# Second pass of a similarity attention: three of seven divisions on GpSimd, five merged pieces in place of four

**Trace summary.** One profiled execution on the slowest core, in us unless ns is written; L12 is line 12 of the kernel. 1 busy time (PEld: TensorE's weight loads), 2 busy tenths in 40 slices (PEclk: granted clock), 3 DMA queues, 4 the chain that ended last, 5 costly groups with the idle time before them and its releaser, 6 DMA issues. The chain is left out here.

```text
span 11349.5 us, 116058 instructions
## 1 busy us (share of the span) xinstructions
PE 8869.8 (78%) x31896; PEld 4966.4 (44%) x31896; DVE 8277.9 (73%) x8821; ACT 4995.3 (44%) x9467; POOL 6259.3 (55%) x3784
## 2 busy tenths in 40 slices
PE   6777767777777777677777799898989796777777
PEld 2333333333333333333333799755454544444434
DVE  7999979999879999799998211162627273876867
ACT  4555535555445555355554010263545452333344
POOL 5999949999859999499998000101010101432523
PEclk8999989999989999899999899898988897666677
DMA  3333323333233333233332000273645444000000
GB/s 109 112 100 105 115 84 100 112 117 101 83 112 110 100 106 115 83 100 113 117 100 83 37 0 0 97 209 116 176 152 146 163 129 137 3 12 14 0 14 6
DMA packets 315716, 1045.97 MB, mean 92 GB/s; under 512 B 36709, under 2 KB 52397, under 8 KB 309942
## 3 DMA queue, kind: packets, MB, share of 16 engines
q1 hardware_dynamic: 315290, 1041.42, 29.3%
HBM read 835.63 MB, written 205.65 MB: 92 GB/s over the span
## 5 line engine op out<-in xcount | busy, mean ns | idle before, releaser
L832 POOL TENSOR_TENSOR sc_g<-sc_h,sc_cs 128x784 f32<-128x784 f32 x2048 | 3748.1, 1848 | 243.3 <-DVE sc_h L788 209.3
L611 PE MATMUL sc_ps_y<-sc_g,ident 128*128 128x392 f32 x8192 | 3306.5, 542 | 112.3 <-DVE y L761 103.5
L611 PEld LDWEIGHTS sc_ps_y<-sc_g,ident 128*128 128x128 f32 x8192 | 1590.7, 208 | 1336.6 <-issue 446.1
L788 DVE TENSOR_TENSOR_SCAN sc_h<-sc_a,sc_state,sc_slot 128x784 f32<-128x784 f32 x1152 | 2127.4, 1847 | 49.6 <-ACT sc_a L683 8.8
L825 POOL TENSOR_TENSOR sc_dbu<-sc_du,sc_bs 128x784 f32<-128x784 f32 x896 | 1664.2, 1857 | 92.6 <-DVE sc_du L751 92.6
L788 DVE TENSOR_TENSOR_SCAN sc_h<-sc_slot,sc_state,sc_dbu 128x784 f32<-128x784 f32 x896 | 1640.9, 1831 | 29.8 <-POOL sc_dbu L825 28.6
L602 PE MATMUL sc_slot<-sc_stk,w_sel 96*128 96x512 bf16 (+1 forms) x2304 | 615.5, 351 | 1236.3 <-DVE sc_h L788 1236.0
L683 ACT ACTIVATE sc_slot<-sc_delta,w_A 128x784 f32<-128x784 f32 x896 | 822.0, 917 | 1220.8 <-DVE sc_h L788 1218.8
L769 DVE TENSOR_TENSOR sc_slot<-sc_du,sc_slot 128x784 f32<-128x784 f32 x1152 | 1106.2, 960 | 129.5 <-PE sc_slot L602 129.4
L683 ACT ACTIVATE sc_a<-sc_delta,w_A 128x784 f32<-128x784 f32 x1152 | 1074.5, 936 | 6.1 <-DVE sc_h L788 3.0
L602 PEld LDWEIGHTS sc_slot<-sc_stk,w_sel 96*128 96x128 bf16 x2304 | 145.7, 98 | 1936.1 <-DVE sc_h L788 1802.7
(11 more groups left out here) (302 smaller groups left out, 12931.1 us busy)
## 6 DMA issues: line engine op xcount, KB each, us to landing
sc_cs<-scan_rows SPq DMA_DIRECT2D x1024, 392.0 KB, 3.7
sc_bs<-scan_rows SPq DMA_DIRECT2D x448, 392.0 KB, 4.7
similarities<-ra_grown SPq DMA_DIRECT2D x112, 784.0 KB, 4.6
rb_prob<-similarities SPq DMA_DIRECT2D x112, 784.0 KB, 5.3
similarities<-ra_grown SPq DMA_DIRECT2D x112, 588.0 KB, 5.0
rb_prob<-similarities SPq DMA_DIRECT2D x112, 588.0 KB, 4.9
ex_up<-in_w SPq DMA_DIRECT2D x16, 1024.0 KB, 9.7
ex_down<-in_w SPq DMA_DIRECT2D x16, 1024.0 KB, 7.4
```

The lines of the kernel that those rows point to most:

```text
L611: m = pe.matmul(ps_y[:, j, 0:HCH], w["ident"][:, :], g[:, i % GR, j * HCH:(j + 1) * HCH], start=(n == 0), stop=(n == NST - 1))
L788: dve.tensor_tensor_scan(h[:, i % HR, order], decays[:, order], inputs[:, order], state[:, k, s:s + 1], ALU.mult, ALU.add).then_inc(h_read ...
L832: pool.tensor_tensor(g[:, i % GR, :], h[:, i % HR, :], cs[:, n, :], ALU.mult).then_inc(g_ready, 1)
```

**Timings so far.**

| What | Value |
|---|---|
| median of three runs | 11330.66 us |
| profiled execution, own time | 11351.22 us |
| span of the profile | 11349.5 us |
| mean granted TensorE clock | 0.868 of full speed |
| second pass of the first image, 7449 to 7678 us: PE busy | 212.25 of 229 us, granted clock 0.96 |
| the same stretch: VectorE, ScalarE, GpSimd busy | 184.41, 132.15, 0.00 us |
| the same stretch: DMA | 62% of the 16 DMA engines' time, 172 GB/s |

**Reference program.**

```python
xn = x / jnp.maximum(jnp.linalg.norm(x, axis=-1, keepdims=True), 1e-12)
sim = jnp.einsum('bnd,bmd->bnm', xn, xn) / TEMP        # TEMP = 0.5
sim = jax.nn.softmax(sim, axis=-1)
sim = sim + jax.nn.softmax(sim, axis=-2)
x_neg = jnp.einsum('bnm,bmd->bnd', sim, x)
y = x - SCALE * x_neg                                  # SCALE = 0.1
```

**Patch.** Pieces 1, 3 and 5 are divided by GpSimd, which counts them on a semaphore of its own; VectorE divides pieces 0, 2, 4 and 6. Pieces 0 and 1 are kept apart, pieces 2 to 6 are merged. ScalarE waits for the one or the other semaphore, by piece.

```diff
--- before.py
+++ after.py
@@ -1026,8 +1026,9 @@
 def similarity_mix_stage(nc, xl, xl_turned, inv_row, e_dram, w):
 
     EVERY = 4
-    APART = 3
+    APART = 2
     MERGED = NSUB - APART
+    POOLED = (1, 3, 5)
     with ExitStack() as ctx:
         sb, ps, sem = opened(nc, ctx, "rb")
         val = sb("val", [BT, EVERY, P])
@@ -1041,6 +1042,8 @@
         loaded = [[sem(f"loaded{r}{g}") for g in range(2)] for r in range(EVERY)]
         val_ready, scaled_ready, p_ready = sem("val_ready"), sem("scaled_ready"), sem("p_ready")
         w_ready, m_ready, mixed, norm = sem("w_ready"), sem("m_ready"), sem("mixed"), sem("norm")
+        pool_p_ready = sem("pool_p_ready")
+        own = [c for c in range(NSUB) if c not in POOLED]
 
         def cut(i):
             return slice(i * SUB, (i + 1) * SUB)
@@ -1095,7 +1098,10 @@
 
                 def grow(k, r):
                     for c in range(NSUB):
-                        wait(act, p_ready, k * NSUB + c + 1)
+                        if c in POOLED:
+                            wait(act, pool_p_ready, k * len(POOLED) + POOLED.index(c) + 1)
+                        else:
+                            wait(act, p_ready, k * len(own) + own.index(c) + 1)
                         if c < APART:
                             wait(act, mixed, (k - 2) * NSUB + c + 1)
                         else:
@@ -1116,6 +1122,16 @@
                 grow(NBT - 1, (NBT - 1) % EVERY)
                 scale(NBT - 1, (NBT - 1) % EVERY)
 
+            @block.gpsimd
+            def _(pool):
+                def body(jj, r, j):
+                    for c in POOLED:
+                        for g, (lo, hi) in enumerate(GROUPS):
+                            if lo <= c < hi:
+                                pool.wait_ge(loaded[r][g], (jj + 1) * 16)
+                        pool.tensor_tensor(prob[:, r, cut(c)], prob[:, r, cut(c)], inv_row[:, cut(c)], ALU.mult).then_inc(pool_p_ready, 1)
+                fours(pool, body)
+
             @block.vector
             def _(dve):
                 def sums(k, r):
@@ -1141,7 +1157,9 @@
                         for g, (lo, hi) in enumerate(GROUPS):
                             if c == lo:
                                 dve.wait_ge(loaded[r][g], (jj + 1) * 16)
-                        dve.tensor_tensor(prob[:, r, cut(c)], prob[:, r, cut(c)], inv_row[:, cut(c)], ALU.mult).then_inc(p_ready, 1)
+                        if c in own:
+                            dve.tensor_tensor(prob[:, r, cut(c)], prob[:, r, cut(c)], inv_row[:, cut(c)],
+                                              ALU.mult).then_inc(p_ready, 1)
                 fours(dve, body)
                 for k in (NBT - 2, NBT - 1):
                     sums(k, k % EVERY)
```

**Estimate beforehand.** PE was taken to stay the limit in the second pass: 28 blocks x 4 images x 0.75 us = 84 us saved, less a little at each stage's start, giving 11250 us, range 11225 to 11295 us.

**Outcome.** New time over old: 1.0065, so slower.

The kernel with the change takes 11401.02 us (median of five runs, 11392.06 to 11423.3), against 11330.66 us before (median of five): a ratio of 1.0065 with a 95% interval of 1.0049 to 1.0082. It is slower by about 70 us where 80 us less were forecast. The profiled execution took 11392.06 us, its span is 11390.4 us.

What follows compares the result with a forecast made beforehand.

Steps and rivals of the forecast that it cites:

- PE sets the pace at 0.376 us an instruction; two fewer save 0.75 us a block.: Second pass: PE loses one product of 2 instructions a block, leaving 6.77 us; 84 us saved in all.
- VectorE stays below PE with about 6.2 us a block.: Second pass: with 3 divisions fewer and one merge more, VectorE needs 5.86 us, about 6.2 with the sums.
- The scan layer shows that the two engines do not disturb each other.: Scan layer: VectorE's 959 ns for 784 columns, no longer per column beside busy GpSimd, was evidence against interference.
- GpSimd's three pieces take 3.2 us and are hidden.: Second pass: 1.06 us estimated per 448-column piece, 3.2 us for three; ScalarE needs them one block later.
- The strongest way to a slower kernel: GpSimd and VectorE get in each other's way on operands that both read from SBUF.: Second pass: VectorE stands still for GpSimd's 3.2 us; block about 9.4 us, kernel about 11540 us; chance of slower 0.10.

**Why the prediction was wrong.**

The prediction said 80 us less; the kernel is 70 us slower (ratio 1.0065). The main cause is that GpSimd's products and VectorE's operations on two SBUF inputs hold each other up: one waits until the other is done. With the three full products on GpSimd the merges (`grown` times the inverse sum, plus `prob`) last 1022 ns and VectorE's divisions (`prob` times `inv_row`) 830 ns on average in 90 us of the stage, where they took 677 and 618 ns before. With VectorE's second operand read from PSUM, all else as in the change, they last 675 and 616 ns: the kernel then takes 11230.52 us, 0.9911 of before. With GpSimd's product cut to one column it takes 11237.69 us, 0.9918 of before. Over the four images of the change each of GpSimd's 336 products holds exactly one VectorE operation. It does not matter whether the two read the same tile: 201 of the held ones are merges, which read neither `inv_row` nor the piece that GpSimd divides.

**PE sets the pace at 0.376 us an instruction; two fewer save 0.75 us a block.** This held as arithmetic. With the holding taken away a block takes 6.76 us (6.77 forecast), and the stage takes 86.1 us less over the four images (84 forecast).

**VectorE stays below PE with about 6.2 us a block.** This is the step that failed. It added up lengths measured while GpSimd had no work in the stage. In the change the waits add 5 x (1.022 - 0.677) + 4 x (0.830 - 0.618) = 2.6 us to a block. VectorE's own work from start to start I estimate at 5.6 us: with five merges and all seven divisions on VectorE a block took 7.22 us, and a division is followed by the next operation after 0.54 us, so three fewer leave 5.6. The sum, 8.2 us, comes to about 0.1 us below the 8.30 us seen between PE's blocks, against 7.52 before. VectorE, busy 58.76 of 60 us, became the limit, and PE waits for its merges.

**The scan layer shows that the two engines do not disturb each other.** In the scan layer, an earlier stage of the same kernel, a VectorE operation of 959 ns on 784 columns, with GpSimd at work beside it, is no longer per column than those of this stage. This argument let the failed step pass, and it did not look at where the operands lie. The operation reads `prep`, which the kernel allocates in PSUM (`prep = ps("prep", ...)`), and `decay` in SBUF: one input in SBUF. It could not show what happens with two. With VectorE's second operand moved to PSUM this stage has one SBUF input as well, and the holding is gone. The Trainium skill, page "SBUF — State Buffer", section "Who interferes with whom", says that a VectorE instruction with two SBUF inputs contends with a GpSimd instruction that reads SBUF; its "Summary: rules for kernel authors" adds that the one issued second blocks until the first has finished. The traces here agree: 1.55 us in place of 0.62 to 0.68 for the held operation, and 0.62 to 0.68 again with one SBUF input.

**GpSimd's three pieces take 3.2 us and are hidden.** Scaling 784 columns down gave 1.06 us a piece; undisturbed it is 1.142 us, and 1.449 us in the change. Hidden they were, as far as ScalarE goes: it waited for them 12 times in the whole kernel, 3.2 us in all. What they cost was not their length in the chain but the operations that they held.

**The strongest way to a slower kernel: GpSimd and VectorE get in each other's way on operands that both read from SBUF.** This was the right mechanism, with a chance of 0.10 for a slower kernel. Its size, 9.4 us a block and 11540 us, was too much: it took VectorE's work by lengths (6.2 us) rather than from start to start (5.6 us), and counted all of GpSimd's 3.2 us as standstill, where 2.6 us were measured.

The split into two apart and five merged is not to blame: with all divisions left on VectorE the kernel takes 11263.3 us, 0.9933 of before, VectorE setting a block of 7.22 us. One piece given to GpSimd uses that gain up (11320.1 us, 0.9999), and three make the loss. With three pieces on GpSimd but the old split the kernel stays as it was (11333.44 us, 1.0002), since PE still needs 7.52 us a block and VectorE's held work, 7.28 us in its shortest blocks, just fits below it. Of the 2.6 us of waits a block about 1.7 fall on the merges and 0.85 on the divisions. Two things stay open: what the kernel would take with only the one or the other in PSUM, since both were moved together, and why the median with all divisions on VectorE lies 63 us below that of before where the stage accounts for 42; the rest of the kernel, whose code is the same, differs by up to 45 us between profiled executions.

**What to carry to other kernels.**

Before work goes to GpSimd, look in which memory each operand of the VectorE operations beside it lies: here a GpSimd product of 1.14 us held a VectorE operation of two SBUF inputs for about 0.9 us, more than the 0.54 us that VectorE was spared (from the start of a division to the next operation), so that each piece handed over was a loss once VectorE set the pace. A measurement from another stage counts as evidence only if its operands lie in the same memories. An operand in PSUM can be the way out where there is room for it: here it gave back 170 us, but the run read one fixed piece of 448 columns in place of the right operands, so it shows the time and not yet a usable kernel.

**What the runs showed of the hardware.**

The holding does not appear as idle time: the held instruction is recorded as a longer one, and VectorE reads as 98% busy with 81 instructions where it did 104 before. A mean length of one group that differs between two traces at equal shapes is the sign to look for.

The held operation ends 0.48 us after the product on average, over the 336 pairs of the change.

GpSimd's product has a fixed part: 1.142 us for 448 columns with nothing held and 1.848 us for 784 in the scan layer give an estimate of 2.1 ns a column and 0.2 us besides, so scaling by columns alone gave too little. A product of 2048 columns elsewhere in the kernel takes 4.517 us, where this estimate gives 4.50. Both sides pay: GpSimd's mean rises from 1.142 to 1.449 us when VectorE reads two SBUF inputs beside it.
